# A larger descriptor memory for GpSimd's DMAs, and SBUF buffers that stages share

## The chip, the cores and the metric

The kernel runs on one core of a Trainium2 chip. The metric is the device time of one execution in microseconds (us). The core has five engines with an instruction stream each: TensorE (PE, matrix products), VectorE (DVE), ScalarE (ACT), GpSimd (POOL) and SyncE (SP, which only issues DMAs and waits). Operands lie in SBUF, 128 partitions wide; PE writes to PSUM banks. DMAs move data between SBUF and DRAM beside the engines. A plain DMA is issued here by SP. An indirect DMA, where each partition has its own address in DRAM, is issued by POOL, which writes its descriptors (who reads what from where) into a piece of SBUF that the program sets aside.

## The reference

```python
h = relu(layernorm(x))                       # x: 6250 nodes x 128 features
h = relu(h @ enc_w1.T + enc_b1) @ enc_w2.T + enc_b2
for w in conv_w:                             # 5 steps of a gated graph network
    m   = h @ w
    agg = segment_sum(m[src], dst, 6250)     # 200000 edges, sorted by dst
    h   = GRU(agg, h)                        # two gates, a candidate, a blend
x = x + sigmoid(relu(relu(h) @ dec_w1.T + dec_b1) @ dec_w2.T + dec_b2)
h   = relu(layernorm(x))
hw  = einsum('ni,rio->rno', h, weight)       # 8 relations and a self part
msg = hw[edge_type, src] + bias[edge_type]
agg = where(in_degree > 0, segment_max(msg, dst, 6250), 0)
x   = x + relu(hw[-1] + agg + bias[-1])
```

## The kernel before

Nodes are padded to 49 tiles of 128 (`TILES`), or 13 windows of 512 (`WINDOWS`). Edges are padded to 128 x 2048 and handled in slabs of 16 columns (`SLAB`): 98 slabs (`SLABS`) of 16 x 128 edges hold them all, so there are 98 x 16 = 1568 columns (`PER`) of 128 edges.

The program is a row of blocks, one per function, and each ends when all engines are through with it.

1. `sort_edges`: DVE sorts keys (dst, src, type) with compare and exchange; PE turns them. Meanwhile SP fills the count matrix in DRAM with zeros. The raw edges lie in `raw`.
2. `work_out_cells`: for each edge the cell of the count matrix (dst by src) that it belongs to, and how often it occurs. Whole-row buffers `scratch`, `index`, `rank` and `through` are used here alone.
3. `describe_edges`: DVE works out `mem["table_index"]` (the row of the message table that each edge needs) and `mem["cap"]` (where a run of equal dst begins), then with PE a histogram of dst. POOL meanwhile writes the first 22 slabs (`SHARE`) of counts to the count matrix: `scatter_slabs`, line 121, one indirect DMA per column, 128 cells of 2 bytes each. After every slab from the third on it waits until the slab two before it has landed.
4. `propagate`: the five steps. The sum over edges is a product of the node messages, split in two f16 parts (`parts[0]`, `parts[1]`, by turns), with the count matrix, which SP loads window by window. POOL scatters the other 76 slabs. Before the load of a window SP waits (lines 96 and 950) until the slabs that this window needs have landed. Steps 0 and 1 run side by side as windows arrive, steps 2 to 4 after that. In the last step the decoder runs along; its buffers are carved out of `late`, which is `parts[1]`, free by then. At the end PE and DVE make a table of messages per node and relation, 49 tiles, which SP stores to DRAM (line 986); `rel_bias` (line 982) is needed for it.
5. `running_maximum`: POOL gathers the message of each edge, one indirect DMA per column (line 1576, 128 rows of 512 bytes), into two slots of one slab. DVE takes a running maximum along the columns (line 1619) and SP stores it.
6. `finish`: POOL gathers each node's maximum (line 1697, 49 indirect DMAs), DVE adds the rest, SP stores the result.

What sets the order around the change are the streams themselves: SP's waits and DMAs run in the order of the code, and so do POOL's. The size of the descriptor memory isn't given, so that the default of the tool holds, 16384 bytes of each partition.

Of the kernel before, what the change touches and what calls it, by code (L numbers as in the profile page):

```python
# [7 lines left out]
ALU = mybir.AluOpType  # L8
ACT = mybir.ActivationFunctionType
F32 = mybir.dt.float32  # L10
BF16 = mybir.dt.bfloat16
F16 = mybir.dt.float16
# [116 lines left out]
def sort_edges(nc, mem, dram):  # L129


    with ExitStack() as ctx:
        def sb(name, shape, dt):
            return ctx.enter_context(nc.sbuf_tensor(name, shape, dt))
# [3 lines left out]

        raw = sb("raw_edges", [P, 3, COLS], I32)
        keys_a, keys_b = mem["keys_a"], mem["keys_b"]  # L140
# [213 lines left out]
def work_out_cells(nc, mem, dram):  # L354


    with ExitStack() as ctx:  # L357
        def sb(name, shape, dt):
            return ctx.enter_context(nc.sbuf_tensor(name, shape, dt))
# [5 lines left out]
        same_cell = sb("same_cell_as_before", [P, COLS + 1], F32)  # L365
        scratch = [sb(f"scratch_{n}", [P, COLS], I32) for n in range(3)]
        index = sb("cell_index", [P, COLS], I32)
        one = sb("one", [P, 1], F32)
        rank = sb("rank_in_cell", [P, COLS], F32)
        through = sb("cell_through", [P, COLS], F32)  # L370
        count = sb("count_at_last", [P, COLS], F32)
# [20 lines left out]
        def _(dve):  # L392
            v = nc.vector
            key = keys.bitcast(I32)
            a, b, c = (s_[:] for s_ in scratch)

# [153 lines left out]
def describe_edges(nc, mem, dram):  # L550


    with ExitStack() as ctx:
        def sb(name, shape, dt):
            return ctx.enter_context(nc.sbuf_tensor(name, shape, dt))
# [6 lines left out]


        low, high = sb("dst_low", [P, PER], BF16), sb("dst_high", [P, PER], BF16)
        iota_f = sb("iota_row", [P, P], F32)
# [42 lines left out]
        def _(sp):  # L608
            for n, to in enumerate((prev, key)):
                sp.dma_start(to, dram["keys"][n:n + P * PER].rearrange("(p c) -> p c", p=P)).then_inc(keys_in, 16)  # L610

        @block.vector
        def _(dve):
# [22 lines left out]

            done(v.tensor_scalar(mem["cap"][:], same, -2.0, 1.0, ALU.mult, ALU.add))
            settled()
            done(v.tensor_scalar(mem["cap"][:], mem["cap"][:], LOWEST, None, ALU.mult))
            done(v.tensor_copy(mem["all_through"][:], xor.bitcast(F32)[:, PER - 1:PER]))  # L640
# [7 lines left out]

            done(v.tensor_scalar(mem["table_index"][:], key, (1 << DST_SHIFT) - 1, None, ALU.bitwise_and))
            done(v.tensor_scalar(prev, key, DST_SHIFT, P - 1, ALU.logical_shift_right, ALU.bitwise_and))  # L650
# [93 lines left out]
def propagate(nc, mem, dram):  # L744
# [25 lines left out]
    with ExitStack() as ctx:  # L770
# [10 lines left out]
        squares = both[:, TILES * FEAT:].rearrange("p (k f) -> p k f", f=FEAT)  # L781
        parts = [sb(f"m_parts_{n}", [P, TILES, 2, FEAT], F16) for n in range(2)]
        window = {name: sb(name, [P, WIN], F32) for name in ("sums", "gate_r", "gate_z", "candidate", "difference", "h_fresh")}
# [5 lines left out]

        ones_mat = sb("ones_matrix", [P, P], F32)  # L790
        into_gates = sb("conv_into_gates", [P, STEPS, 3 * FEAT], F32)
# [14 lines left out]
        table = both[:, :SLOTS * RELS * FEAT].rearrange("p (s c) -> p s c", s=SLOTS)  # L806
        stats, moments = sb("row_stats", [P, 4, 6], F32), sb("row_moments", [P, 4, 2], F32)
        std, rstd, eps = sb("row_std", [P, 4], F32), sb("row_rstd", [P, 4], F32), sb("second_eps", [P, 1], F32)
        bias_in, eps_set = sem("relation_bias_in"), sem("second_eps_set")
        dec_pre1, dec_act1, dec_pre2, dec_act2 = sem("dec_pre1"), sem("dec_act1"), sem("dec_pre2"), sem("dec_act2")  # L810
# [113 lines left out]
        def _(sp):  # L924
# [56 lines left out]
            sp.wait_ge(half_done[1], (FINAL - WAVES) * WINDOWS)  # L981
            sp.dma_start(rel_bias, dram["rel_bias"][:, :RELS * FEAT].broadcast_to([P, RELS * FEAT])).then_inc(bias_in, 16)
            rows = dram["table"].rearrange("(k p r) f -> k p (r f)", p=P, r=RELS)
            for k in range(TILES):
                sp.wait_ge(rows_biased, 2 * k + 2)
                sp.dma_start(rows[k], table[:, k % SLOTS, :]).then_inc(rows_out[k % SLOTS], 16)
            for slot in range(SLOTS):
                sp.wait_ge(rows_out[slot], 16 * len(range(slot, TILES, SLOTS)))
            sp.wait_ge(x_in, 32)

        @block.tensor
# [370 lines left out]
        def _(dve):  # L1362
            v = nc.vector
            AX = mybir.AxisListType.X
            v.memset(ones_mat[:], 1.0).then_inc(consts, 1)
            v.tensor_tensor(gate_bias[:], w.wide("bih", 0, 2), w.wide("bhh", 0, 2), ALU.add).then_inc(consts, 1)
# [372 lines left out]
def build(nc, dram):  # L1739
    def scratch(name, shape, dt):  # L1740
        dram[name] = nc.dram_tensor(f"scratch_{name}", shape, dt, kind="Internal").ap()

    scratch("keys", (2 + SORTED,), I32)
    scratch("counts", (COUNT_CELLS + SPARE_CELLS, 1), F16)
    scratch("table", (ROWS * RELS, FEAT), F32)
    scratch("maxima", (NO_EDGE_ROW + 1, FEAT), F32)
    with ExitStack() as ctx:
        def sb(name, shape, dt):
            return ctx.enter_context(nc.sbuf_tensor(name, shape, dt))

        mem = {"psum": ctx.enter_context(nc.psum_tensor("banks", [P, 8, WIN], F32)),
               "ident": sb("identity", [P, P], F32), "packed": sb("packed", [P, PACKED], F32)}
        mem["weight"] = Weights(mem["packed"])
        mem["guard"], mem["needed"] = sb("guard", [1, 1], I32), sb("landed_needed", [1, 2, WINDOWS], I32)
        mem["table_index"] = sb("table_index", [P, PER], I32)
        mem["cap"] = sb("cap", [P, PER], F32)
        mem["all_through"] = sb("all_through", [P, 1], F32)
        mem["h"] = sb("h", [P, ROWS], F32)
        mem["run_in_end"] = sb("run_in_end", [P, 1], I32)
        mem["node_place"] = sb("node_place", [P, TILES], I32)  # L1760


        mem["x1"] = sb("x1", [P, TILES, FEAT], F32)
        with ExitStack() as cells:
            mem["cells"] = cells.enter_context(nc.sbuf_tensor("cells", [P, HOLDING, BLOCK_WORDS], I32))
            mem["landed"] = [cells.enter_context(nc.semaphore(f"cells_landed_{slot}")) for slot in range(2)]
            with ExitStack() as fill:
                for name, dt in (("keys_a", F32), ("keys_b", F32), ("spare_cells", I32), ("place_in_row", F32)):
                    mem[name] = fill.enter_context(nc.sbuf_tensor(name, [P, COLS], dt))
                mem["zeros"] = fill.enter_context(nc.sbuf_tensor("zeros", [P, TILES * WIN // 2 // FILLS], F32))  # L1770
                mem["zero_filled"] = fill.enter_context(nc.semaphore("zero_filled"))
                sort_edges(nc, mem, dram)
                work_out_cells(nc, mem, dram)
            mem["zeros"] = mem["zero_filled"] = None
            describe_edges(nc, mem, dram)
            propagate(nc, mem, dram)
        mem["base"] = sb("self_part", [P, TILES, FEAT], F32)
        running_maximum(nc, mem, dram)
        finish(nc, mem, dram)
# [35 lines left out]
```

## Time and profile before

| | |
|---|---|
| median of 3 runs | 5935.37 us (5934.02 to 5936.37) |
| the profiled execution | 5934.81 us |
| its span, from first to last instruction | 5933.1 us |
| POOL busy | 3075.5 us, 52% of the span, 3203 instructions |
| PE busy | 2149.2 us, 36% |
| DVE busy | 1892.6 us, 32% |
| ACT busy | 362.5 us, 6% |

The page gives the share of busy time of each engine in 40 slices of the span (148.3 us each), the waits and what ended them, and groups of equal instructions. An instruction's busy time on POOL is the writing of the descriptors; the transfer itself runs on afterwards and is not in it. "issue" names idle time of an engine in which it waited for nothing that the profile can show. The names that the views use for tensors are those of the program, without buffer numbers.

### The profile page before, as it was taken

The numbers are of one execution on the slowest core, as the hardware profiler recorded it, in microseconds if no ns is written. First come the engines' busy times: TensorE is split into PE (matmuls) and PEld (weight loads), VectorE is DVE, ScalarE is ACT, GpSimd is POOL, SyncE is SP. The second block draws the span as 40 slices with busy tenths as digits, with TensorE's granted clock in tenths as the row PEclk, the third lists the DMA queues.
The fourth block names the chain that finished last, engine by engine and source line by source line (L and its number), as shares of the span: only waits on it lengthen the run. The fifth ranks groups of instructions, "written<-read, shape, count | busy, mean of one in ns | idle before, by whom it ended". The sixth has DMA issues, their size and how long they took to land. (4 is left out here: it accounts for less than half of the span.)

```text
span 5933.1 us, 31226 instructions
## 1 busy us (share of the span) xinstructions
PE 2149.2 (36%) x9792; PEld 1092.0 (18%) x9792; DVE 1892.6 (32%) x3515; ACT 362.5 (6%) x562; POOL 3075.5 (52%) x3203
## 2 busy tenths in 40 slices
PE   0113532302233546789999999800000000000000
PEld 0113531101111222344444444400000000000000
DVE  9999962100000001122111122522322222232232
ACT  0100001100000000012111122100000000000000
POOL 0005777777777777700000000077777777777776
PEclk9655556656666777999999999955555555555555
DMA  9400000101111323446777766433333333333332
GB/s 413 186 0 18 0 0 22 44 0 47 51 54 58 105 90 116 131 110 200 247 233 237 233 219 220 189 101 101 101 108 101 101 106 103 101 102 108 101 101 92
DMA packets 511498, 689.85 MB, mean 116 GB/s; under 512 B 107429, under 2 KB 450726, under 8 KB 498198
## 3 DMA queue, kind: packets, MB, share of 16 engines
q1 hardware_dynamic: 409398, 581.66, 28.5%
q0 software_dynamic: 101984, 106.70, 6.9%
q8 instruction: 66, 1.08, 0.1%
q14 instruction: 50, 0.41, 0.0%
HBM read 470.95 MB, written 217.20 MB: 116 GB/s over the span
## 5 line engine op out<-in xcount | busy, mean ns | idle before, releaser
L1576 POOL DMA_INDIRECT gathered<-scratch_table,table_index x1568 | 1489.9, 950 | 1818.4 <-ACTq L1537 1318.0
L121 POOL DMA_INDIRECT scratch_counts<-cells x1568 | 1528.1, 975 | 512.6 <-issue 508.9
L1619 DVE SCALAR_TENSOR_TENSOR best<-best,cap_slots,gathered 128x128 f32<-128x128 f32 x1568 | 554.9, 354 | 1376.3 <-DMA gathered<-scratch_table,table_index 1324.1
L1151 PE MATMUL banks<-counts_window,m_parts 128*128 128x512 f16 (+1 forms) x2548 | 584.0, 393 | 873.3 <-DMA counts_window<-scratch_counts 853.9
L1044 PE MATMUL banks<-counts_window,m_parts 128*128 128x512 f16 (+1 forms) x3822 | 798.1, 368 | 5.4 <-DMA counts_window<-scratch_counts 3.8
L1655 PE MATMUL banks<-identity,all_through_spread 128*128 128x128 f32 x1 | 0.4, 448 | 1986.6 <-DVE all_through_spread L1630 1986.6
L1425 DVE SCALAR_TENSOR_TENSOR difference<-banks,packed,gate_r 128x512 f32<-128x512 f32 (+1 forms) x65 | 46.8, 720 | 1765.9 <-ACT gate_z L1281 1765.8
L1151 PEld LDWEIGHTS banks<-counts_window,m_parts 128*128 128x128 f16 x2548 | 251.9, 103 | 1200.8 <-issue 923.1
L1044 PEld LDWEIGHTS banks<-counts_window,m_parts 128*128 128x128 f16 x3822 | 363.1, 98 | 435.4 <-issue 38.8
L1655 PEld LDWEIGHTS banks<-identity,all_through_spread 128*128 128x128 f32 x1 | 0.2, 183 | 1986.7 <-issue 1986.7
L593 POOL IOTA iota_row<- 128x128 f32 x1 | 0.2, 242 | 481.4 <-POOLq L357 481.4
L734 PE MATMUL banks<-one_hot_low,one_hot_high 128*64 128x128 bf16 x1536 | 183.8, 314 | 135.8 <-DVE one_hot_high L662 135.8
L660 DVE TENSOR_TENSOR one_hot_low<-banks,dst_low 128x2048 bf16<-128x2048 f32 x98 | 223.2, 2277 | 0.0
L734 PEld LDWEIGHTS banks<-one_hot_low,one_hot_high 128*64 128x64 bf16 x1536 | 160.8, 173 | 158.8 <-DVE one_hot_high L662 158.8
L1404 DVE SCALAR_TENSOR_TENSOR m_parts<-banks,h_scale,m_parts 128x512 f16<-128x512 f32 (+1 forms) x65 | 46.8, 720 | 260.2 <-ACT m_parts L1257 260.2
L1059 PE MATMUL banks<-h,packed 128*128 128x512 f32 (+1 forms) x260 | 127.2, 571 | 0.0
L1273 ACT ACTIVATE sums<-banks,h_unscale 128x512 f32<-128x512 f32 (+1 forms) x52 | 34.4, 662 | 1472.2 <-PE banks L1151 1295.5
L1058 PE MATMUL banks<-sums,conv_into_gates 128*128 128x512 f32 (+1 forms) x236 | 116.6, 576 | 10.1 <-ACT sums L1273 10.1
L662 DVE TENSOR_TENSOR one_hot_high<-banks,dst_high 128x1024 bf16<-128x1024 f32 x98 | 118.6, 1210 | 0.0
L182 DVE TENSOR_TENSOR keys_b<-keys_a 128x512 f32<-128x512 f32 (+1 forms) x138 | 93.1, 674 | 0.4
L183 DVE TENSOR_TENSOR keys_b<-keys_a 128x512 f32<-128x512 f32 (+1 forms) x138 | 92.9, 673 | 0.0
L182 DVE TENSOR_TENSOR keys_a<-keys_b 128x512 f32<-128x512 f32 x134 | 91.4, 682 | 0.3
(241 smaller groups left out, 1859.0 us busy)
## 6 DMA issues: line engine op xcount, KB each, us to landing
counts_window<-scratch_counts SPq DMA_DIRECT2D x48, 3200.0 KB, 11.6
counts_window<-scratch_counts SPq DMA_DIRECT2D x48, 3072.0 KB, 11.3
scratch_maxima<-best SPq DMA_DIRECT2D x98, 1024.0 KB, 4.0
scratch_counts<-zeros SPq DMA_DIRECT2D x13, 6272.0 KB, 51.1
counts_window<-scratch_counts SPq DMA_DIRECT2D x55, 512.0 KB, 5.9
scratch_counts<-cells POOLq DMA_INDIRECT x1568
scratch_table<-counts_window SPq DMA_DIRECT2D x49, 512.0 KB, 2.6
gathered<-scratch_table,table_index POOLq DMA_INDIRECT x1568
```

The source lines that it names most:

```text
L121: nc.gpsimd.indirect_dma_start(out=dram["counts"], out_offset=bass.IndirectOffsetOnAxis(ap=indices[:, s, j:j + 1], axis=0), in_=counts[:, ...
L182: done(v.tensor_tensor(d[:, :, 0, :], s[:, :, 0, :], s[:, :, 1, turn], ALU.min))
L183: done(v.tensor_tensor(d[:, :, 1, turn], s[:, :, 0, :], s[:, :, 1, turn], ALU.max))
L660: v.tensor_tensor(hot_low[s][:], psum[:, IOTA, 0:P].unsqueeze(1).broadcast_to([P, SLAB, P]), low[:, columns].unsqueeze(2).broadcast_to([P, ...
L662: v.tensor_tensor(hot_high[s][:], psum[:, IOTA, 0:HIGH].unsqueeze(1).broadcast_to([P, SLAB, HIGH]), high[:, columns].unsqueeze(2).broadcas ...
L734: last = mm(psum[0:HIGH, HIST, 0:P], hot_high[s][:, j, :], hot_low[s][:, j, :], start=False, stop=False, skip_group_check=True)
L1044: last = mm(psum[:, sums_bank(t, n), :width], parts[t % 2][:, k, i, :], counts[:, k, :width], start=(k == 0 and i == 0), stop=(k == TILES ...
L1058: mm(psum[:, bank, :width], into_gates[:, t, gate * FEAT:(gate + 1) * FEAT], sums_of(t, n)[:, :width], start=True, stop=False)
L1059: mm(psum[:, bank, :width], w("whh", gate), hw, start=False, stop=True)
L1151: last = mm(bank, source[:, k, i, :], counts[:, at_, :width], start=(is_first and n == 0 and i == 0), stop=(is_last and n == len(places) - ...
L1576: nc.gpsimd.indirect_dma_start(out=rows[:, slot, j, :], out_offset=None, in_=dram["table"], in_offset=bass.IndirectOffsetOnAxis(ap=mem["ta ...
L1619: v.scalar_tensor_tensor(out=best[:, slot, j, :], in0=before, scalar=cap_slots[:, slot, j:j + 1], in1=rows[:, slot, j, :], op0=ALU.min, op ...
```

## The change

The program asks for 32768 bytes of descriptor memory per partition, twice as much as before. These 16384 bytes more are found by letting buffers share their place. The raw edges of the sort and three buffers of `work_out_cells` lie in `x1`, three more in `h`; neither tensor is in use before `propagate`. `ones_mat` becomes a part of `sums_b`. `parts[1]` is allocated once for the whole program as `mem["late_parts"]`. The table indices and caps no longer have a place of their own: `describe_edges` makes them in buffers that live only there and SP stores both in DRAM (128 x 1568 words each); in `propagate`, behind the load of `rel_bias`, SP loads both into the end of `late_parts`. The small statistics of the second norm move to the same buffer. No arithmetic changes, nor its order.

```diff
-        raw = sb("raw_edges", [P, 3, COLS], I32)
+        raw = mem["x1"][:].rearrange("p k f -> p (k f)")[:, :3 * COLS].bitcast(I32).rearrange("p (n c) -> p n c", n=3)
...
-        scratch = [sb(f"scratch_{n}", [P, COLS], I32) for n in range(3)]
-        index = sb("cell_index", [P, COLS], I32)
+        scratch = [mem["h"][:, n * COLS:(n + 1) * COLS].bitcast(I32) for n in range(3)]
+        free = mem["x1"][:].rearrange("p k f -> p (k f)")
+        index, rank, through = free[:, :COLS].bitcast(I32), free[:, COLS:2 * COLS], free[:, 2 * COLS:3 * COLS]
...
+        table_index, cap = sb("table_index", [P, PER], I32), sb("cap", [P, PER], F32)
+        kept = sem("edge_rows_kept")
...
+            sp.wait_ge(key_step.sem, KEY_STEPS)
+            sp.dma_start(dram["table_index"], table_index[:]).then_inc(kept, 16)
+            sp.dma_start(dram["cap"], cap[:]).then_inc(kept, 16)
+            sp.wait_ge(kept, 32)
...
-        parts = [sb(f"m_parts_{n}", [P, TILES, 2, FEAT], F16) for n in range(2)]
+        parts = [sb("m_parts", [P, TILES, 2, FEAT], F16), mem["late_parts"]]
...
-        ones_mat = sb("ones_matrix", [P, P], F32)
+        ones_mat = sums_b[:, :P]
...
-        stats, moments = sb("row_stats", [P, 4, 6], F32), sb("row_moments", [P, 4, 2], F32)
+        small = late[:, 3 * WIN + RELS * FEAT:ROWS - 2 * PER]
+        stats, moments = small[:, 0:24].rearrange("p (k c) -> p k c", c=6), small[:, 24:32].rearrange("p (k c) -> p k c", c=2)
...
             sp.dma_start(rel_bias, dram["rel_bias"][:, :RELS * FEAT].broadcast_to([P, RELS * FEAT])).then_inc(bias_in, 16)
+            sp.dma_start(mem["table_index"], dram["table_index"]).then_inc(edges_back, 16)
+            sp.dma_start(mem["cap"], dram["cap"]).then_inc(edges_back, 16)
...
             sp.wait_ge(x_in, 32)
+            sp.wait_ge(edges_back, 32)
...
-        mem["table_index"] = sb("table_index", [P, PER], I32)
-        mem["cap"] = sb("cap", [P, PER], F32)
...
+        mem["late_parts"] = sb("late_parts", [P, TILES, 2, FEAT], F16)
+        late = mem["late_parts"][:].rearrange("p k i f -> p (k i f)").bitcast(F32)
+        mem["table_index"] = late[:, ROWS - 2 * PER:ROWS - PER].bitcast(I32)
+        mem["cap"] = late[:, ROWS - PER:]
...
-    nc = bacc.Bacc("TRN2", target_bir_lowering=False, num_devices=1)
+    nc = bacc.Bacc("TRN2", target_bir_lowering=False, num_devices=1, dynamic_dma_scratch_size=32768)
```

## Rows read from the trace of the kernel before

**Rows 1.** The page's slices: busy tenths of DVE and POOL in 40 slices.

```profile
DVE  9999962100000001122111122522322222232232
POOL 0005777777777777700000000077777777777776
```

**Rows 2.** Groups of POOL: count | busy us, mean ns | idle before, what ended it.

```profile
L121 POOL DMA_INDIRECT scratch_counts<-cells x1568 | 1528.1, 975 | 512.6 <-issue 508.9 <-POOLq L553 3.7
L1576 POOL DMA_INDIRECT gathered<-scratch_table,table_index x1568 | 1489.9, 950 | 1818.4 <-ACTq L1537 1318.0 <-issue 500.4
L1697 POOL DMA_INDIRECT node_maxima<-scratch_maxima,node_place x49 | 48.7, 994 | 18.5 <-issue 14.6 <-PEq L1680 3.9
```

**Rows 3.** Groups of DVE, the running maximum.

```profile
L1619 DVE SCALAR_TENSOR_TENSOR best<-best,cap_slots,gathered 128x128 f32<-128x128 f32 x1568 | 554.9, 354 | 1376.3 <-DMA gathered<-scratch_table,table_index 1324.1
```

**Rows 4.** Waits of SP's queue: us in total, times, longest; whole span.

```profile
SPq L96 <- DMA scratch_counts<-cells: 934.0, 19, 219.4
```

**Rows 5.** POOL's timeline, 3985 to 3998 us: start, duration, instruction [idle before].

```profile
3988.47 0.94 POOL L1576 DMA_INDIRECT gathered<-scratch_table,table_index  x1 [0.30 <-issue]
3991.47 0.94 POOL L1576 DMA_INDIRECT gathered<-scratch_table,table_index  x1 [2.06 <-issue]
```

**Rows 6.** Groups of POOL in the stretches 3847 to 3989, 3989.5 to 4131.5, 5698 to 5840.

```profile
L1576 POOL DMA_INDIRECT gathered<-scratch_table,table_index x113 | 107.3, 950 | 1352.1 <-ACTq L1537 1318.0 <-issue 34.1
...
L1576 POOL DMA_INDIRECT gathered<-scratch_table,table_index x112 | 106.4, 950 | 35.9 <-issue 35.9
...
L1576 POOL DMA_INDIRECT gathered<-scratch_table,table_index x111 | 105.5, 950 | 35.6 <-issue 35.6
```

**Rows 7.** Groups of POOL in the stretches 489.3 to 639, 639.5 to 781.5, 946 to 1108.

```profile
L121 POOL DMA_INDIRECT scratch_counts<-cells x113 | 114.8, 1016 | 34.3 <-issue 34.3
...
L121 POOL DMA_INDIRECT scratch_counts<-cells x112 | 107.2, 957 | 35.6 <-issue 35.6
...
L121 POOL DMA_INDIRECT scratch_counts<-cells x113 | 125.7, 1112 | 37.8 <-issue 34.1 <-POOLq L553 3.7
```

**Rows 8.** POOL's timeline around two gaps of the scatter, 637 and 2404 us.

```profile
637.37 0.96 POOL L121 DMA_INDIRECT scratch_counts<-cells  x1 [0.30 <-issue]
640.06 0.97 POOL L121 DMA_INDIRECT scratch_counts<-cells  x1 [1.73 <-issue]
...
2403.61 0.96 POOL L121 DMA_INDIRECT scratch_counts<-cells  x1 [0.30 <-issue]
2410.01 0.96 POOL L121 DMA_INDIRECT scratch_counts<-cells  x1 [5.44 <-issue]
```

**Rows 9.** Waits of POOL: us in total, times, longest.

```profile
POOL scratch_counts L121 <- issue: 508.9, 1567, 5.4
POOL gathered L1576 <- issue: 500.4, 1567, 2.1
```

**Rows 10.** DMA issues: count, KB each, median us to landing.

```profile
key<-scratch_keys SPq DMA_DIRECT2D x1, 784.0 KB, 6.3
node_maxima<-scratch_maxima,node_place POOLq DMA_INDIRECT x49, 2.5
```

**Rows 11.** Waits of SP's queue in 2407 to 2437, 2497 to 2520, 2520 to 2560.

```profile
SPq L96 <- DMA scratch_counts<-cells: 22.0, 1, 22.0
...
SPq L96 <- DMA scratch_counts<-cells: 13.6, 1, 13.6
...
SPq L96 <- DMA scratch_counts<-cells: 37.4, 1, 37.4
```

**Rows 12.** Timelines, 925 to 1000 us: DVE's first instruction of `propagate`, POOL's first scatter.

```profile
947.41 0.17 DVE L1365 MEMSET ones_matrix<- 128x128 f32 x1 [101.39 <-PEq L553]
...
947.96 0.96 POOL L121 DMA_INDIRECT scratch_counts<-cells  x1 [3.68 <-POOLq L553]
```

**Rows 13.** SP's timeline, 3640 to 3760 us.

```profile
3722.37 2.16 SPq L982 DMA_DIRECT2D m_parts<-in_rel_bias  x1
3756.21 2.49 SPq L986 DMA_DIRECT2D scratch_table<-counts_window  x2
```

More of the change, by code:

```diff
@@ L365, in work_out_cells @@
         same_cell = sb("same_cell_as_before", [P, COLS + 1], F32)
-        scratch = [sb(f"scratch_{n}", [P, COLS], I32) for n in range(3)]
-        index = sb("cell_index", [P, COLS], I32)
+        scratch = [mem["h"][:, n * COLS:(n + 1) * COLS].bitcast(I32) for n in range(3)]
+        free = mem["x1"][:].rearrange("p k f -> p (k f)")
+        index, rank, through = free[:, :COLS].bitcast(I32), free[:, COLS:2 * COLS], free[:, 2 * COLS:3 * COLS]
         one = sb("one", [P, 1], F32)
-        rank = sb("rank_in_cell", [P, COLS], F32)
-        through = sb("cell_through", [P, COLS], F32)
         count = sb("count_at_last", [P, COLS], F32)
@@ L394, in _ @@
             key = keys.bitcast(I32)
-            a, b, c = (s_[:] for s_ in scratch)
+            a, b, c = scratch
             def done(ins):
@@ L635, in _ @@
             done(v.tensor_tensor_scan(xor.bitcast(F32), same, ones_row[:], 1.0, ALU.mult, ALU.mult))
-            done(v.tensor_scalar(mem["cap"][:], same, -2.0, 1.0, ALU.mult, ALU.add))
+            done(v.tensor_scalar(cap[:], same, -2.0, 1.0, ALU.mult, ALU.add))
             settled()
-            done(v.tensor_scalar(mem["cap"][:], mem["cap"][:], LOWEST, None, ALU.mult))
+            done(v.tensor_scalar(cap[:], cap[:], LOWEST, None, ALU.mult))
             done(v.tensor_copy(mem["all_through"][:], xor.bitcast(F32)[:, PER - 1:PER]))
@@ L647, in _ @@
             done(v.tensor_tensor(mem["run_in_end"][:], run_in[:], no_run[:], ALU.add))
-            done(v.tensor_scalar(mem["table_index"][:], key, (1 << DST_SHIFT) - 1, None, ALU.bitwise_and))
+            done(v.tensor_scalar(table_index[:], key, (1 << DST_SHIFT) - 1, None, ALU.bitwise_and))
             done(v.tensor_scalar(prev, key, DST_SHIFT, P - 1, ALU.logical_shift_right, ALU.bitwise_and))
@@ L781, in propagate @@
         squares = both[:, TILES * FEAT:].rearrange("p (k f) -> p k f", f=FEAT)
-        parts = [sb(f"m_parts_{n}", [P, TILES, 2, FEAT], F16) for n in range(2)]
+        parts = [sb("m_parts", [P, TILES, 2, FEAT], F16), mem["late_parts"]]
+        assert STEPS % 2 == 1 and 3 * WIN + RELS * FEAT <= ROWS - 2 * PER
         window = {name: sb(name, [P, WIN], F32) for name in ("sums", "gate_r", "gate_z", "candidate", "difference", "h_fresh")}
@@ L806, in propagate @@
         table = both[:, :SLOTS * RELS * FEAT].rearrange("p (s c) -> p s c", s=SLOTS)
-        stats, moments = sb("row_stats", [P, 4, 6], F32), sb("row_moments", [P, 4, 2], F32)
-        std, rstd, eps = sb("row_std", [P, 4], F32), sb("row_rstd", [P, 4], F32), sb("second_eps", [P, 1], F32)
-        bias_in, eps_set = sem("relation_bias_in"), sem("second_eps_set")
+        small = late[:, 3 * WIN + RELS * FEAT:ROWS - 2 * PER]
+        stats, moments = small[:, 0:24].rearrange("p (k c) -> p k c", c=6), small[:, 24:32].rearrange("p (k c) -> p k c", c=2)
+        std, rstd, eps = small[:, 32:36], small[:, 36:40], sb("second_eps", [P, 1], F32)
+        bias_in, eps_set, edges_back = sem("relation_bias_in"), sem("second_eps_set"), sem("edge_rows_back")
         dec_pre1, dec_act1, dec_pre2, dec_act2 = sem("dec_pre1"), sem("dec_act1"), sem("dec_pre2"), sem("dec_act2")
@@ L1364, in _ @@
             AX = mybir.AxisListType.X
-            v.memset(ones_mat[:], 1.0).then_inc(consts, 1)
+            v.memset(ones_mat, 1.0).then_inc(consts, 1)
             v.tensor_tensor(gate_bias[:], w.wide("bih", 0, 2), w.wide("bhh", 0, 2), ALU.add).then_inc(consts, 1)
@@ L1746, in build @@
     scratch("maxima", (NO_EDGE_ROW + 1, FEAT), F32)
+    scratch("table_index", (P, PER), I32)
+    scratch("cap", (P, PER), F32)
     with ExitStack() as ctx:
```

## The prediction

> **What bounds the kernel now.** I read the slices first: POOL is at work from the fourth slice to the seventeenth and again from the twenty-sixth to the end, and through both stretches evenly at seven tenths [rows 1]. The groups of POOL say what that is: two streams of 1568 indirect DMAs, each with some 0.95 us of descriptor writing and a gap of about 0.3 us [rows 2]. A steady seven tenths is such a stream with its gaps, so POOL's pace is 1.25 to 1.26 us per transfer. Then I asked whether anybody waits for it. In the second stream DVE's running maximum is busy for 554.9 us and idle for 1324.1 us until gathered rows land [rows 3]: POOL is the bound from 3848 us to the end of the gathers. In the first stream SP waits 934.0 us in 19 pieces for scattered counts before it may load a window [rows 4]; the late windows still wait 22.0, 13.6 and 37.4 us for them [rows 11]. So the first two steps follow POOL as well, and what POOL gains in either stream should come off the end.
>
> Last I looked for unevenness within the streams, in POOL's own timeline. Between two gathers there is usually 0.30 us; once it is 2.06 us [rows 5]. Counting instructions between such long gaps gives the pattern on which all rests: 113 gathers, a long gap, then 112, and so on to a rest of 111 [rows 6]; 113 + 12 x 112 + 111 = 1568, so 13 long gaps. The scatter has the same: 113, then 112, and after the end of the block of `describe_edges`, at 946 us, again 113 [rows 7]. There the count begins anew. With 352 scatters in that block, the long gaps come before number 113, 225 and 337 (counted from 0); with 1216 in the next, before 113, 225 and so on to 1121: 3 + 10 = 13. The 49 gathers at the end are too few for one.
>
> **What a long gap is, and its price.** It comes after a number of transfers that doesn't depend on what they carry (256 bytes or 64 KB in all), so it is a resource that each transfer of 128 rows takes alike. From the start of one gather to the start of the next over the gap it is 3.00 us [rows 5], and a gather of the same kind takes 2.5 us to land [rows 10]. So POOL seems to wait until nearly the newest transfer has landed, and then has the whole resource again (less one: 113 the first time, 112 later). In the gathers a gap costs 2.06 - 0.30 = 1.76 us. In the scatter it costs from 1.73 - 0.30 = 1.43 us to 5.44 - 0.30 = 5.14 us [rows 8]. The mean follows from the sums: the gathers' 500.4 us are 13 x 2.06 + 1554 x 0.305; the scatter's 508.9 us less 1554 x 0.305 leave 34.9 us for 13 gaps, 2.69 us each, 2.38 us over an ordinary one [rows 9]. All 26 gaps together cost 13 x 1.76 + 13 x 2.38 = 54 us; that is all there is to win.
>
> **The change part by part.** *Larger descriptor memory.* If the memory were the only resource, twice of it would let 2 x 113 or 227 transfers pass, and 226 each time after. The gathers would stop before 227, 453 and so on to 1357, 6 times; the scatter once in the first block and 5 times in the second. 14 gaps go, 7 in each stream.
>
> [...]
>
> But the rows show one limit alone. [...] Then the gaps come before 128, 255 and so on: 12 in the gathers (the last before 1525), 2 and 9 in the scatter. 3 gaps go: 2 x 2.38 + 1.76 = 6.5 us.
>
> *Stores in `describe_edges`.* SP gets a wait for DVE's 18th key step and two stores of 784 KB. Behind them on SP's queue stands nothing but the end of the block. POOL ends that block: DVE has been idle 101.39 us when the next one begins, and POOL 3.68 us [rows 12]. The key load of the same size took 6.3 us to land [rows 10]. Two stores early in a block of some 450 us are covered; at nothing. Without that cover they would cost about 2 x 6.3 us.
>
> *Loads in `propagate`.* They stand on SP's queue after the issue of `rel_bias` at 3722.37 us, when no count load is left, and ahead of the table stores, the first of which is issued at 3756.21 us [rows 13]. Two loads of 784 KB, at 6.3 us each if one runs after the other [rows 10], are over by 3738 us: 18 us to spare; at nothing. If they came late they would cost at most 12.6 us. The wait at the end of the block comes after the 49 table stores, so it is over before it begins.
>
> *Shared places.* The buffers keep shape and type, and their new hosts are first written by a later block, so there is no new wait: at nothing, and no row gives a sign either way. `ones_mat` is read by one product before step 1 writes `sums_b`.
>
> **Sum.** The profiled execution took 5934.8 us (a span of 5933.1 us), the median of the runs is 0.6 us more. 5934.8 - 6.5 + 0.6 = 5929 us. The range of this case alone: the two scatter gaps at 1.43 or 5.14 each give 4.6 to 12.0 us, and the 11 that remain fall beside other count loads than today, which I put at 4 us either way: 5919 to 5935 us.
>
> **The rivals.**
> *Memory is the only limit.* 7 x 2.38 + 7 x 1.76 = 29 us less: 5906 us. [...] The scatter's part lies between 7 x 1.43 = 10 us and some 22 us, and the 0.5 us by which a gap outlasts a landing could grow with the transfers to be cleared, 12 x 0.5 = 6 us at most: 5900 to 5919 us.
> *The setting changes nothing in the pattern.* If the interval is set by something of which neither size nor list changes (112 is also 7 slabs of 16), or the wider memory isn't used, gaps stay at 113 and 112: 5935 us. Against it: 113 at first is no multiple of a slab.
> *Slower: a dearer descriptor.* POOL's 3185 transfers (1568 + 1568 + 49) each write into the larger memory; if that is a little slower per transfer, everything bound by POOL is. The rows show that the pace can differ by what is written: 957 ns for a scatter and 950 ns for a gather in undisturbed stretches [rows 6, 7]. Another 7 ns would cost 22 us: 5929 + 22 = 5951 us. It turns the forecast into more than 0.2% slower from (11.9 + 6.5) / 3185 = 5.8 ns on. Against it: within a stream the mean doesn't change from the first 113 gathers to the last 111 [rows 6], so where in the memory a descriptor lies costs nothing.
>
> **How the numbers follow.** I give the second limit near 128 a chance of 0.52, memory alone 0.33, no change of pattern 0.07, dearer descriptors 0.08. The prediction is that of the first, 5929 us. The range reaches to the second, whose 5906 us I want in it with most of its bounds, and to the third: 5899 to 5938 us; it leaves out the last and a little of the second. About 0.2% of the time, 11.9 us, is what a measurement of this kernel can tell from no change. Faster by more than that (under 5923.5 us): all of memory alone and about an eighth of the first case, 0.40. Within it: 0.52. Slower: 0.08.
>
> **What would show it right or wrong.** Count POOL's gathers from the first to the first gap over 1.5 us: 128 or close to it by the forecast, 227 by memory alone, 113 by no change. The sum of the idle time of the gathers should fall from 500.4 by 1.8 us in the first case, by 12 us in the second. The mean of an undisturbed gather should stay at 950 ns; at 957 the slower rival is at work. The first table store should still follow `rel_bias` by some 34 us; if it comes later, the loads are not covered. The forecast is wrong altogether if the time that POOL gains in the scatter doesn't come through steps 2 to 4, that is if the start of the gathers doesn't move by what the scatter gained.

## The result and the profile after

The changed kernel takes 5898.07 us (median of 4 runs, 5893.85 to 5902.37) beside 5934.84 us for the kernel before: a ratio of 0.9937, 95% interval 0.9925 to 0.9949. That is 36.8 us less, and just below the predicted range. The profiled execution is the longest of the four, 5902.37 us with a span of 5900.6 us.

The waits of POOL in the changed kernel (total, times, longest) answer to [rows 9]; L1588 is now the line of the gathers:

```profile
POOL gathered L1588 <- ACTq L1549: 1321.4, 1, 1321.4
...
POOL scratch_counts L121 <- issue: 477.7, 1567, 0.3
POOL gathered L1588 <- issue: 477.6, 1567, 0.3
...
POOL scratch_counts L121 <- POOLq L553: 12.8, 1, 12.8
...
POOL node_maxima L1709 <- PEq L1692: 11.7, 1, 11.7
...
POOL scratch_maxima L1599 <- DVE run_in_maxima L1653: 2.7, 1, 2.7
```

The third numbers are what to look at. The longest gap before a scatter was 5.4 us and before a gather 2.1 us; now both are 0.3 us. Not 3 and not 14 of the 26 long gaps went, but all of them: the idle time fell by 508.9 - 477.7 = 31.2 us in the scatter and by 500.4 - 477.6 = 22.8 us in the gathers.

Two waits have grown, both at the end of a block: 12.8 us where [rows 12] has 3.68 us, and 11.7 us ahead of the 49 last gathers. What POOL does there is a DRAIN, an instruction that ends each block. The view of one line's instructions gives the two drains, first of the kernel before (lines 553 and 1537; duration in ns as min/median/max, start), then of the changed kernel (553 and 1549):

```profile
L553 POOLq DRAIN  x1: 1363/1363/1363, 945.7 to 945.7; - x1
...
L1537 POOLq DRAIN  x1: 1512/1512/1512, 5859.4 to 5859.4; - x1
```

```profile
L553 POOLq DRAIN  x1: 10510/10510/10510, 942.3 to 942.3; - x1
...
L1549 POOLq DRAIN  x1: 9352/9352/9352, 5818.2 to 5818.2; - x1
```

They are 9.1 and 7.8 us longer. In the kernel before a fourteenth long gap also stood in the join behind the gathers, two single transfers that carry a running maximum on from one partition to the next. Its timeline, and that of the changed kernel:

```profile
5856.93 1.03 POOL L1587 DMA_INDIRECT scratch_maxima<-run_in_maxima,run_in_end  x1 [5.13 <-issue]
5861.85 0.96 POOL L1697 DMA_INDIRECT node_maxima<-scratch_maxima,node_place  x1 [3.89 <-PEq L1680]
```

```profile
5815.69 1.03 POOL L1599 DMA_INDIRECT scratch_maxima<-run_in_maxima,run_in_end  x1 [2.73 <-DVE run_in_maxima L1653]
5828.44 0.96 POOL L1709 DMA_INDIRECT node_maxima<-scratch_maxima,node_place  x1 [11.71 <-PEq L1692]
```

The gap was 5.13 us long and is now 2.73 us, the time until DVE's maximum is ready. The stretches of both spans, from the starts of POOL's transfers, account for the whole difference of these two executions, 32.5 us (the medians differ by 36.8 us):

| stretch | before | after |
|---|---|---|
| to the first scatter | 489.4 | 490.2 |
| first to last scatter | 2039.6 | 2019.1 |
| last scatter to first gather | 1319.0 | 1322.3 |
| first to last gather | 1989.3 | 1966.8 |
| last gather to first of the 49 | 24.6 | 30.0 |
| to the end | 71.2 | 72.2 |
| span | 5933.1 | 5900.6 |

The scatter's 20.5 us are 31.2 less the longer drain of 9.1 and 1.6 of smaller things. The stretch in the middle is steps 2 to 4 on PE; in the twelve profiled kernels of this study it lies between 1313 and 1322 us, with no order that follows their edits.

The new DMAs are covered. In SP's timeline the two reloads follow `rel_bias`, and the first table store comes 34.7 us after it; before the change it came 33.8 us after it [rows 13]:

```profile
3705.20 2.14 SPq L991 DMA_DIRECT2D late_parts<-in_rel_bias  x1
3707.39 0.43 SPq L992 DMA_DIRECT2D late_parts<-scratch_table_index  x1
3707.86 0.43 SPq L993 DMA_DIRECT2D late_parts<-scratch_cap  x1
3739.85 18.91 SPq L997 DMA_DIRECT2D scratch_table<-counts_window  x9
```

The DMA issues between 3600 and 3850 us (KB, median us to landing):

```profile
late_parts<-scratch_table_index SPq DMA_DIRECT2D x1, 784.0 KB, 6.3
late_parts<-scratch_cap SPq DMA_DIRECT2D x1, 784.0 KB, 7.8
```

The second has landed by 3716 us, 24 us ahead of the first table store.

### The profile page after: what moved, and what is told of

Same layout as the page of the kernel before. It is cut to its first block and busy times, and to the rows that moved or that the text cites. A ratio compares the mean times of both kernels' runs of the same rounds, so it can differ in the third digit from the quotient of the medians.

```text
span 5900.6 us, 31232 instructions
## 1 busy us (share of the span) xinstructions
PE 2146.7 (36%) x9792; PEld 1092.5 (19%) x9792; DVE 1892.8 (32%) x3515; ACT 362.2 (6%) x562; POOL 3078.5 (52%) x3203
## 5 line engine op out<-in xcount | busy, mean ns | idle before, releaser
L1588 POOL DMA_INDIRECT gathered<-scratch_table,late_parts x1568 | 1490.2, 950 | 1798.9 <-ACTq L1549 1321.4
L121 POOL DMA_INDIRECT scratch_counts<-cells x1568 | 1529.7, 976 | 490.5 <-issue 477.7
L1163 PE MATMUL banks<-counts_window,m_parts 128*128 128x512 f16 (+1 forms) x1274 | 289.3, 393 | 770.8 <-DMA counts_window<-scratch_counts 770.8
L1056 PE MATMUL banks<-counts_window,m_parts 128*128 128x512 f16 (+1 forms) x2548 | 536.1, 369 | 4.0 <-DMA counts_window<-scratch_counts 3.1
L1163 PE MATMUL banks<-counts_window,late_parts 128*128 128x512 f16 (+1 forms) x1274 | 289.5, 388 | 82.3 <-DMA counts_window<-scratch_counts 63.0
L1163 PEld LDWEIGHTS banks<-counts_window,m_parts 128*128 128x128 f16 x1274 | 126.2, 103 | 934.3 <-issue 792.5
L1056 PEld LDWEIGHTS banks<-counts_window,m_parts 128*128 128x128 f16 x2548 | 243.4, 99 | 293.9 <-issue 34.2
L1056 PE MATMUL banks<-counts_window,late_parts 128*128 128x512 f16 (+1 forms) x1274 | 264.7, 368 | 1.4 <-DMA counts_window<-scratch_counts 1.4
L1163 PEld LDWEIGHTS banks<-counts_window,late_parts 128*128 128x128 f16 x1274 | 124.1, 102 | 242.6 <-issue 103.9
L1056 PEld LDWEIGHTS banks<-counts_window,late_parts 128*128 128x128 f16 x1274 | 121.0, 98 | 142.9 <-issue 8.5
```

What stands on the lines that cost most here:

```text
L121: nc.gpsimd.indirect_dma_start(out=dram["counts"], out_offset=bass.IndirectOffsetOnAxis(ap=indices[:, s, j:j + 1], axis=0), in_=counts[:, ...
L1056: last = mm(psum[:, sums_bank(t, n), :width], parts[t % 2][:, k, i, :], counts[:, k, :width], start=(k == 0 and i == 0), stop=(k == TILES ...
L1163: last = mm(bank, source[:, k, i, :], counts[:, at_, :width], start=(is_first and n == 0 and i == 0), stop=(is_last and n == len(places) - ...
L1588: nc.gpsimd.indirect_dma_start(out=rows[:, slot, j, :], out_offset=None, in_=dram["table"], in_offset=bass.IndirectOffsetOnAxis(ap=mem["ta ...
```

## The experiments

Each group ran on one chip beside the kernel before, whose median was 5941.9, 5939.1 and 5934.9 us in the three groups. The order is that in which the theory changed.

**e1: the rest of the change without the larger memory.**

```diff
-    nc = bacc.Bacc("TRN2", target_bir_lowering=False, num_devices=1, dynamic_dma_scratch_size=32768)
+    nc = bacc.Bacc("TRN2", target_bir_lowering=False, num_devices=1, dynamic_dma_scratch_size=16384)
```

> The changed kernel with the descriptor memory put back to 16384 bytes: shared buffers, stores and reloads alone. If the memory took the long gaps away, they are all back: 13 of about 1.8 us over an ordinary gap in the gathers, 13 in the scatter, first after 113 transfers, then after 112; the block end of describe_edges is back from 12.8 to about 3.7 us of idle POOL; the time is that of the kernel before, 5935 us within 4, since stores, reloads and sharing cost nothing. If it was the new places of the indices and buffers that took the gaps away, there are none and the time is near 5898 us.

Measured: 5942.78 us, ratio 1.0001 (0.9991 to 1.0010). The waits of POOL:

```profile
POOL scratch_counts L121 <- issue: 511.0, 1567, 5.5
POOL gathered L1588 <- issue: 500.9, 1567, 2.2
...
POOL node_maxima L1709 <- PEq L1692: 3.9, 1, 3.9
POOL scratch_counts L121 <- POOLq L553: 3.7, 1, 3.7
```

All gaps are back and both drains short. Shared buffers, stores and reloads cost nothing that can be measured, the interval being 0.1% either way; the whole effect is the size of the memory.

**e2: the kernel before with 1 KB more, and nothing else.** Two theories stood here. *Lots*: POOL clears the 112 oldest transfers together and waits only for the last of them. *Newest*: a full memory always makes it wait for the newest transfer. By the room of 113 transfers in 16384 bytes [rows 6, 7], 17408 bytes have room for 17408 / 16384 x 113 = 120, an estimate.

```diff
-    nc = bacc.Bacc("TRN2", target_bir_lowering=False, num_devices=1)
+    nc = bacc.Bacc("TRN2", target_bir_lowering=False, num_devices=1, dynamic_dma_scratch_size=17408)
```

> The kernel before with one edit, 17408 bytes of descriptor memory (1 KB more, room for some 120 transfers), nothing shared. Lots theory: POOL makes room by clearing the 112 oldest transfers together, waiting for the last of that lot; with room for 113 that one is nearly the newest, with 120 it is 8 transfers or 10 us old and has landed. Then there is no gap over 0.4 us in either stream, 54 us go; the block end of describe_edges has 352 - 3 x 112 = 16 transfers to clear as before and stays at 3.7 us; the gathers end with 114 to clear, so the end of running_maximum is 8 us longer as in the changed kernel; time about 5934.8 - 54 - 2 + 8 = 5887 us, some 10 us under the changed kernel. Newest theory: whenever the memory is full POOL waits for the newest transfer; the changed kernel has no gap only because a list of records was full first, and that one clears without a wait. Then there are gaps of 1.8 us after each 119 or 120 transfers, 12 or 13 in the gathers, and the time is 5931 to 5936 us.

Measured: 5888.15 us (5884.6 to 5891.88), ratio 0.9913 (0.9896 to 0.9929). The waits of POOL:

```profile
POOL scratch_counts L121 <- issue: 477.7, 1567, 0.3
POOL gathered L1576 <- issue: 477.6, 1567, 0.3
...
POOL node_maxima L1697 <- PEq L1680: 11.7, 1, 11.7
POOL scratch_counts L121 <- POOLq L553: 3.7, 1, 3.7
```

Its drains at the ends of `describe_edges`, `propagate` and `running_maximum`:

```profile
L553 POOLq DRAIN  x1: 1363/1363/1363, 942.1 to 942.1; - x1
...
L770 POOLq DRAIN  x1: 7887/7887/7887, 2522.7 to 2522.7; - x1
...
L1537 POOLq DRAIN  x1: 9352/9352/9352, 5801.3 to 5801.3; - x1
```

No gap is left with room for only some seven transfers more, so *newest* falls. The drains fit *lots*: 352 - 3 x 112 = 16, 1216 - 10 x 112 = 96 and 1570 - 13 x 112 = 114 transfers left, at 0.082 us each from the first two. So 1 KB does what the change does with 16 KB, without any sharing, and avoids one of the two long drains.

**e3: is there a second limit below the 226 or 227 transfers that 32768 bytes hold, by an estimate from the 113 in half of them?** The edit is to the changed kernel. The long drain tells how many transfers were left; another number of transfers in `describe_edges` makes the two answers differ.

```diff
-SHARE = 22
+SHARE = 24
```

> The changed kernel with 24 instead of 22 slabs scattered in describe_edges: 384 and 1184 transfers instead of 352 and 1216. The time that POOL's drain at a block's end takes tells how many transfers were not cleared yet: 1.36 us with 16, 7.89 us with 96, so 0.0816 us each. If a list of 128 records sets when a lot of 112 is cleared, 384 - 3 x 112 = 48 are left (a drain of 3.9 us) and 1184 - 10 x 112 = 64 (5.3 us). If the memory, with room for 227, sets it, 384 - 2 x 112 = 160 are left (13.1 us) and 1184 - 9 x 112 = 176 (14.4 us). Time: 5898 us less 6 us in the first case, plus 3 us in the second.

Measured: 5890.69 us (one run), and the drains at the ends of `describe_edges` and `propagate`:

```profile
L553 POOLq DRAIN  x1: 3977/3977/3977, 981.7 to 981.7; - x1
...
L777 POOLq DRAIN  x1: 5274/5274/5274, 2526.9 to 2526.9; - x1
```

That is 48 and 64 transfers at 0.082 us each. The second limit exists. From the changed kernel, which still holds 128 at the end of 352 (a drain of 10.51 us), and from this one, which has cleared three lots within 384, it lies between 128 and 159 transfers; the memory's 227 is excluded. What it is a limit of these runs do not show; the expectation's list of 128 records is a supposition of the author.

**e4: the changed kernel with half the memory of the kernel before.** By the 113 in 16384 bytes, 143.7 to 145.0 bytes a transfer (16384 / 114 and 16384 / 113), 8192 bytes have room for 56, an estimate.

```diff
-    nc = bacc.Bacc("TRN2", target_bir_lowering=False, num_devices=1, dynamic_dma_scratch_size=32768)
+    nc = bacc.Bacc("TRN2", target_bir_lowering=False, num_devices=1, dynamic_dma_scratch_size=8192)
```

> [...] If the number that fits the memory sets the interval of the gaps, there is one after 56 transfers and then after each 55 or 56: 27 or 28 in the gathers and as many in the scatter, each at least as long as with 16384 bytes, since a smaller memory can only make POOL wait for a transfer that is as new: 28 x 1.8 and 28 x 2.4 us, about 5880 + 118 = 5998 us. If gaps stay at 113 and 112, the memory is not what counts.

Measured: 5886.22 us (one run). The expectation failed entirely. The waits of POOL:

```profile
POOL gathered L1588 <- issue: 477.6, 1567, 0.3
POOL scratch_counts L121 <- issue: 477.2, 1567, 0.3
```

Its drains at the three ends:

```profile
L553 POOLq DRAIN  x1: 1363/1363/1363, 941.4 to 941.4; - x1
...
L777 POOLq DRAIN  x1: 1354/1354/1354, 2526.6 to 2526.6; - x1
...
L1549 POOLq DRAIN  x1: 2818/2818/2818, 5809.3 to 5809.3; - x1
```

With room for 56 transfers, as estimated, there is no gap either, and the drains leave 16, 16 and 34: 352 - 7 x 48, 1216 - 25 x 48, 1570 - 32 x 48. The lot is 48 here. 48 and 112 are the largest multiples of 16 that lie below the rooms 56, 113 and 120. This gave the theory in its last form: a mark stands at every 16th transfer, POOL clears up to the last mark and waits for the transfer at that mark. In the kernel before the last mark of 113 is at 112, so that only one transfer is newer; in all the others it lies further back. Where the 16 comes from is not shown: in this program every 16th transfer is also the last of a slab (`SLAB`), and no run changes that.

**e5: the kernel before with a smaller memory and the same bad remainder.** By the same estimate 7168 bytes have room for 49 transfers, and 49 = 3 x 16 + 1, as 113 = 7 x 16 + 1.

```diff
-    nc = bacc.Bacc("TRN2", target_bir_lowering=False, num_devices=1)
+    nc = bacc.Bacc("TRN2", target_bir_lowering=False, num_devices=1, dynamic_dma_scratch_size=7168)
```

> [...] Marks theory, formed on e2 to e4: the oldest transfers are cleared up to a mark that stands at every 16th transfer, and POOL waits for the transfer at that mark. With room for 113 the mark is at 112 and with 49 at 48, both one short of the newest, so it waits; with 120 the mark is 8 back and with 56 (mark 48) 8 back too, so it doesn't. Then 7168 bytes bring the gaps back although 8192 have none: after 49 transfers and then after each 48, 32 in the gathers and 7 + 25 in the scatter, each at 1.7 to 2.2 us over an ordinary gap or more; 5886 + 64 x 1.76 to 64 x 2.4 us, 6000 to 6040 us. Rival: gaps belong to large memories alone (a lot of 112 takes long to clear, one of 48 doesn't); then there are none and the time is 5886 us.

Measured: 5941.64 us (one run). Groups of POOL from the first gather to the first gap, and on to the second:

```profile
L1576 POOL DMA_INDIRECT gathered<-scratch_table,table_index x49 | 46.5, 950 | 1326.9 <-ACTq L1537 1312.2 <-issue 14.6
...
L1576 POOL DMA_INDIRECT gathered<-scratch_table,table_index x48 | 45.6, 951 | 15.7 <-issue 15.7
```

The waits of POOL:

```profile
POOL gathered L1576 <- issue: 511.7, 1567, 1.5
POOL scratch_counts L121 <- issue: 507.6, 1567, 3.5
```

The gaps are back at 49 and 48, although there are none at 8192 bytes: the remainder decides, not the size. The price was expected wrongly. A gap costs about 1.1 us in the gathers ((511.7 - 477.6) / 32) and 0.9 us in the scatter, not 1.76 and 2.4, so the time stays 60 us under the expected range. What makes a stop with a lot of 48 shorter than one with 112 is the time between the landing of the transfer at the mark and the next start (second table under e9); in kernels that needn't wait, a lot of either size shows no gap.

**e6: the kernel before with room for 63 or 64.** At 143.7 to 145.0 bytes a transfer, 9216 bytes have room for 63 or 64, an estimate; the expectation takes it to be 64.

```diff
-    nc = bacc.Bacc("TRN2", target_bir_lowering=False, num_devices=1)
+    nc = bacc.Bacc("TRN2", target_bir_lowering=False, num_devices=1, dynamic_dma_scratch_size=9216)
```

> [...] By the marks theory it depends on whether the mark at the 64th itself counts. If it does, POOL waits for the newest transfer after each 64: 24 gaps in the gathers of at least 1.8 us, 23 in the scatter, 5885 + 47 x 2 to 3 us, 5980 to 6030 us, and the drains leave 32, 64 and 34 (2.6, 5.3 and 2.8 us). If it doesn't, as the list of 128 that was cleared by 112 suggests, lots of 48 are cleared, 16 back: no gaps, drains of 64, 64 and 34 transfers (5.3, 5.3 and 2.8 us), time 5889 us.

Measured: 5878.11 us (one run), no gaps, drains of 1363, 1354 and 2818 ns, so 16, 16 and 34 left. Neither version of the expectation had this: lots of 48 leave 16 after 352 and 1216 only if room is made already for the 64th. So 9216 bytes hold no more than 63, and a transfer takes more than 9216 / 64 = 144.0 bytes. What the expectation calls the list of 128 is the limit of e3, which lies between 128 and 159.

**e7: the kernel before with half its memory.**

```diff
-    nc = bacc.Bacc("TRN2", target_bir_lowering=False, num_devices=1)
+    nc = bacc.Bacc("TRN2", target_bir_lowering=False, num_devices=1, dynamic_dma_scratch_size=8192)
```

> The kernel before with 8192 bytes, half the memory, one edit. Marks theory: room for 56, mark 48, no gaps, drains of 16, 16 and 34 transfers (1.36, 1.36 and 2.8 us): 5880 to 5888 us, no slower than the changed kernel with four times the memory. Memory theory (more memory, fewer stops): 27 gaps in the gathers, near 6000 us.

Measured: 5881.66 us (5880.02 to 5885.29), ratio 0.9908 (0.9891 to 0.9924). The waits of POOL:

```profile
POOL scratch_counts L121 <- issue: 477.7, 1567, 0.3
POOL gathered L1576 <- issue: 477.5, 1567, 0.3
```

There are no long gaps. The kernel before with half its memory is ahead of the changed kernel, by intervals that just miss each other.

**e8 and e10: the drain under cover.** A drain of POOL is put where POOL waits for the stores anyway, in the kernel before with 17408 and with 9216 bytes.

```diff
+            nc.gpsimd.drain()
             for slot in range(2):
                 pool.wait_ge(written[slot], 16 * (SLABS // 2))
             pool.wait_ge(consts, CONSTS)
```

> The kernel of e2 (17408 bytes) with one more instruction: a drain of POOL behind the last gather, ahead of its wait for the stores of the maxima, in which it is idle for 12.6 us. If a drain costs 0.0816 us for each transfer not yet cleared and clears them for good, the early one takes some 9.4 us under cover and the one at the block's end falls from 9.35 to about 1.5 us or less: 7.8 us under e2, 5880 us on the chip of e2. If the drain's time is a wait for something else, the end keeps its 9.35 us and the time is that of e2, 5888 us.

> The best that theory offers in one edit and one line: the kernel before with 9216 bytes and the early drain of e8. No gaps; drains of 16 transfers at the end of describe_edges (1.36 us), and at the end of running_maximum 2.8 us move under cover. If a drain costs 0.0816 us per transfer left, it gains 2.6 us on e6 and e7 and equals e8: 5874 to 5881 us.

Measured for e8: 5879.3 us (5872.1 to 5880.45), ratio 0.9898 (0.9881 to 0.9914), and the two drains of `running_maximum`; the first is issued early and waits for the engine, so its duration is not its work:

```profile
L1580 POOLq DRAIN  x1: 24267/24267/24267, 5772.3 to 5772.3; - x1
...
L1537 POOLq DRAIN  x1: 207/207/207, 5806.2 to 5806.2; - x1
```

It ends at 5796.6 us, 9.2 us after the last gather, and what follows it started 12.6 us after that gather as in e2. The drain at the end fell from 9.35 to 0.21 us, and the stretch from the last gather to the first of the 49 from 30.1 to 20.9 us. e10: 5874.23 us (5873.02 to 5876.5), ratio 0.9899 (0.9882 to 0.9915), the stretch 21.1 us. The intervals of e2, e7, e8 and e10 overlap, so their order rests on the traces. Those of e7, e8 and e10 lie below the changed kernel's (0.9925 to 0.9949), that of e2 overlaps its lower end.

**e9: the kernel before with three transfers newer than the mark.** At 144.0 (e6) to 145.0 bytes a transfer, 14336 bytes have room for 98 or 99, an estimate; the expectation takes 99, the last mark at 96, three back, and POOL waiting for the transfer at that mark.

```diff
-    nc = bacc.Bacc("TRN2", target_bir_lowering=False, num_devices=1)
+    nc = bacc.Bacc("TRN2", target_bir_lowering=False, num_devices=1, dynamic_dma_scratch_size=14336)
```

> [...] In the gaps of the kernel before, the next gather starts 4.25 us after the start of the transfer at the mark; at the ordinary pace three back is 5.0 us, so the gathers have no gap. In the scatter a mark's transfer takes 2.5 us in quiet stretches and up to some 7.6 us where a window is loaded, so most clearings cost nothing and a few up to 2.6 us. Lots of 96: 352 - 288 = 64, 1216 - 1152 = 64 and 1570 - 1536 = 34 left, drains of 5.3, 5.3 and 2.8 us. Time 5880 to 5890 us. If instead any nearness to the newest counts, gaps after 99 and then each 96 transfers, 16 in the gathers, cost 1 us or more each: 5910 us or more.

Measured: 5890.43 us (one run). The only long gaps of the whole execution are two in the scatter; between them lie 480 = 5 x 96 transfers, and from the start of the block to the first of them 675 = 99 + 6 x 96, so that the room is 99. POOL's timeline:

```profile
1819.74 0.96 POOL L121 DMA_INDIRECT scratch_counts<-cells  x1 [1.38 <-issue]
...
2429.07 0.96 POOL L121 DMA_INDIRECT scratch_counts<-cells  x1 [1.15 <-issue]
```

POOL's group between the two, 1818.8 to 2428.5 us:

```profile
L121 POOL DMA_INDIRECT scratch_counts<-cells x480 | 462.1, 963 | 147.4 <-issue 147.4
```

The drains at the three ends, 64, 64 and 34 transfers:

```profile
L553 POOLq DRAIN  x1: 5283/5283/5283, 941.8 to 941.8; - x1
...
L770 POOLq DRAIN  x1: 5274/5274/5274, 2530.7 to 2530.7; - x1
...
L1537 POOLq DRAIN  x1: 2818/2818/2818, 5813.6 to 5813.6; - x1
```

Gaps and drains came as expected, and the time 0.4 us above the expected range. With three newer transfers the next one starts, at the ordinary pace, 5.0 us after the one at the mark; that is enough for every gather, and not for every scatter. It isn't nearness to the newest as such that costs, but how long ago the transfer at the mark landed.

All sizes in one view. The rooms of 49 and 113 were counted before the first gap, that of 99 follows from e9's 675. They ask for no more than 14336 / 99 = 144.8 bytes a transfer, and e6 asks for more than 144.0; the rooms of 56, 63 and 120 are an estimate from these, bytes / 144.5 rounded down:

| bytes | room | lot | newer than the mark | long gaps in the gathers |
|---|---|---|---|---|
| 7168 | 49 | 48 | 1 | 32 |
| 8192 | 56 | 48 | 8 | 0 |
| 9216 | 63 | 48 | 15 | 0 |
| 14336 | 99 | 96 | 3 | 0 |
| 16384 | 113 | 112 | 1 | 13 |
| 17408 | 120 | 112 | 8 | 0 |
| 32768 | 128 to 159, by e3 | 112 | 16 to 47 | 0 |

The drains at all sizes up to 17408 bytes agree with these rooms.

The traces also record when each transfer lands, and that tells more than the lengths of the gaps. The time from the landing of the transfer at the mark to the start of the transfer that was held up is nearly the same at every stop of a kind:

| stops | lot | number | next start after the landing at the mark, us |
|---|---|---|---|
| kernel before, scatter | 112 | 13 | 1.81 |
| kernel before, gathers | 112 | 13 | 1.80 |
| e9, scatter | 96 | 3 | 1.62 |
| e5, scatter | 48 | 32 | 1.06 |
| e5, gathers | 48 | 32 | 1.06 |

In the scatter of the kernel before the landing itself took from 2.1 to 5.9 us (the 7.6 us that e9's expectation takes for it are 5.9 and the 1.81 behind it), and the time behind it stays at 1.81 us. So it is this transfer that POOL waits for, not the newest: where the landing of the newest can be told, in seven gathers of e1, the next start follows it by 0.45 to 0.61 us. Behind the landing a time is added that grows with the lot; 0.50 us and 0.0117 us for each transfer of the lot give all three sizes, an estimate from this table. A transfer at the mark that has landed can therefore still cost a stop, if it landed less than that long before the next start. In e9 this leaves 5.0 - 1.62 = 3.4 us for the landing; every gather at a mark took less (at most 2.55 us), and three scatters took more, 3.54, 4.28 and 4.51 us. The first of these three has a gap of only 0.42 us.

One stop does not fit, the fourteenth of the kernel before, in the join. DVE had already worked on the rows of the transfer before it, so everything had landed; yet POOL's next transfer starts 3.20 us after DVE's maximum, and 0.85 us after it in the changed kernel. The drain behind it, 1.51 us, fits 18 transfers left by the price of 0.082 us each, not the 2 that fourteen lots of 112 leave (0.21 us in e8). So a clearing can hold POOL up where nothing is left to land; why, and what it cleared there, stays open.

## Why the prediction was wrong

- *The bound.* POOL's two streams set the time, and what POOL gained in the scatter came through: the first gather starts 16.3 us earlier, the last scatter 19.7 us. This held.
- *The pattern and what it costs.* 113, then 112, 13 and 13 gaps, 54 us in all. The idle time that went is 31.2 + 22.8 = 54.0 us, and e1 brought it back. This held, as a sum over all gaps.
- *The step that failed* is in "Larger descriptor memory": "Then the gaps come before 128, 255 and so on ... 3 gaps go". The limit of 128 was the author's supposition. No run shows gaps before 128, 255 and so on, nor the 6.5 us in the sum: the changed kernel has no gap over 0.3 us. A second limit is there, between 128 and 159 (e3), but a clearing that it forces costs nothing. The text took the price of a gap from rows where the mark was one transfer behind and carried it to all other limits. Under that lies its reading that POOL waits "until nearly the newest transfer has landed": by the landings it waits for the transfer at the mark, and is held until 1.80 us after that. With a limit of 128 transfers or more the mark is at least 16 transfers back, 16 x 1.25 = 20 us, and no stop is left. The rival of memory alone has the same fault: the 14 gaps that it takes away and its 5906 us rest on the same price, only with other counts. Instead of 6.5 or 29 us, 54 us of gaps went.
- *The clue that was passed over* stood in the prediction: POOL "has the whole resource again (less one: 113 the first time, 112 later)". The one that stayed was the newest transfer, so POOL does not wait for everything; it clears a lot that ends at a certain transfer. The question to ask was what ends the lot, and how old that transfer would be with another room.
- *A term that was missing*: the drain at a block's end, +9.1 us in `describe_edges` and +7.8 us in the join, less 2.4 us for the gap there. The drains were in the trace of before, and the first two (1.36 and 7.89 us) differ by what is left uncleared, 16 and 96 transfers; the prediction counted no cost for leaving more. These 14.5 us are a quarter of the 54 us.
- *Stores, reloads and shared places at nothing*: e1 gives 1.0001 for them all. This held, and so did the cover of the reloads.
- *Dearer descriptors*: the mean of a gather is 950 ns after as before, the group rows of the changed kernel and [rows 2] alike. This rival had nothing in it.
- *The range* ended at 5899 us because both cases at its lower side were priced too low; the bound that the text itself had worked out, 54 us for all gaps, would have put it at 5881.

## What to carry to other kernels

When a stall comes after a fixed count, find out what it waits for before you cost a larger buffer: how often a buffer fills and how long one waits when it fills are two questions, and a little room behind the thing waited for may remove the wait altogether. Here half the memory does more than twice the memory (ratios of 0.9908 and 0.9937), and 1 KB more at least as much (0.9913); try the nearest sizes on both sides before making room for a large one. And a queue that is cleared late is cleared at some other place: look at the drains at the ends of blocks, and put one where the engine waits anyway.

## What the runs showed of the hardware that was not expected

- The stops of POOL come every 48 (e5), 96 (e9) or 112 transfers (kernel before, e1), and the drains fit a clearing of its indirect DMAs in such lots. With a full memory the next transfer starts no sooner than 1.06, 1.62 or 1.81 us after the last one of the lot has landed, by the size of the lot; in a stream whose last one of the lot landed earlier there is no stop. The default of 16384 bytes, with room for 113 transfers of 128 rows, is one of the sizes where that transfer is the newest but one: 13 stops of 1.76 us among 1568 gathers.
- Less memory can be faster than more: 8192 bytes 5881.66 us, 16384 bytes 5939.1 us on the same chip.
- A drain of POOL costs 0.082 us for each transfer that isn't cleared yet, as the lots count them: 1.36 us with 16, 3.98 with 48, 5.27 with 64, 7.89 with 96, 10.51 with 128. The 1.51 us at the end of the join in the kernel before has no count that is sure.
- Open: whether the lots end at multiples of 16 by POOL's own rule or because the program's slabs do; why the stop in the join cost 2.4 us with everything landed. A room with the mark two transfers back was not tried; from 2.45 us to landing, 1.80 us behind it and three steps of 1.25 us, an estimate for the gathers is 0.5 us for each stop.
